# Seven stages of a transformer kernel put into two blocks, with each stage's first instructions placed inside the end of the stage ahead of it, and the key mask split over four row groups

**Trace summary.** One profiled execution on the slowest core, in us unless ns is written; L12 is line 12 of the kernel. 1 busy time (PEld: TensorE's weight loads), 2 busy tenths in 40 slices (PEclk: granted clock), 3 DMA queues, 4 the chain that ended last, 5 costly groups with the idle time before them and its releaser, 6 DMA issues. The chain is left out here.

```text
span 1268.1 us, 24927 instructions
## 1 busy us (share of the span) xinstructions
PE 1142.7 (90%) x9793; PEld 844.3 (67%) x9793; DVE 741.2 (58%) x1589; ACT 702.3 (55%) x1284; POOL 415.7 (33%) x601
## 2 busy tenths in 40 slices
PE   1879799699999999999998789979869997999998
PEld 0668357578888888888885556654536664466667
DVE  5858646455556556566561479974638994622224
ACT  2578541265666656666665256766346775644440
POOL 3200001133332323444444334421543532644441
PEclk9889799899999999999999899999979998999999
DMA  4500000100000000000000000000000000000000
GB/s 171 196 1 1 1 1 1 67 1 1 2 1 2 1 2 1 2 1 2 1 2 1 1 2 2 2 2 1 1 1 2 2 2 1 1 1 9 10 1 17
DMA packets 6529, 16.31 MB, mean 13 GB/s; under 512 B 1312, under 2 KB 3568, under 8 KB 5520
## 3 DMA queue, kind: packets, MB, share of 16 engines
q1 hardware_dynamic: 6416, 14.74, 3.2%
HBM read 13.69 MB, written 1.05 MB: 12 GB/s over the span
## 5 line engine op out<-in xcount | busy, mean ns | idle before, releaser
L1188 POOL TENSOR_TENSOR work<-work 128x1024 f32<-128x1024 f32 x64 | 121.3, 1896 | 275.8 <-DVE work L1281 275.8
L1268 DVE TENSOR_REDUCE work<-psum 128x8 f32<-128x1024 f32 x64 | 78.0, 1219 | 95.5 <-PE psum L1077 95.5
L1211 ACT ACTIVATE work<-work 128x1024 f32<-128x1024 f32 x64 | 67.4, 1053 | 98.3 <-DVE work L1272 98.3
L1279 DVE TENSOR_REDUCE work<-work 128x8 f32<-128x1024 f32 x64 | 77.4, 1209 | 70.3 <-ACT work L1211 70.3
L1615 PEld LDWEIGHTS psum<-w_down,work 128*128 128x128 f32 x768 | 99.5, 191 | 24.5 <-issue 22.0
L957 ACT ACTIVATE work<-psum 128x512 f32<-128x512 f32 x128 | 72.8, 596 | 62.5 <-PE psum L836 61.6
L1615 PE MATMUL psum<-w_down,work 128*128 128x128 f32 x768 | 100.6, 275 | 0.7 <-DVE x L1716 0.7
L995 DVE TENSOR_REDUCE work<-psum 128x8 f32<-128x1024 f32 x64 | 75.4, 1219 | 33.2 <-PE psum L822 33.2
L1708 DVE TENSOR_TENSOR work<-psum,big 128x512 f32<-128x512 f32 x69 | 47.3, 690 | 81.0 <-PE psum L1590 79.2
L836 PEld LDWEIGHTS psum<-ident,work 128*128 128x128 f32 x512 | 56.5, 141 | 43.1 <-issue 27.9
L1272 DVE TENSOR_TENSOR work<-psum,work 128x1024 f32<-128x1024 f32 x64 | 78.4, 1225 | 6.4
(11 more groups left out here) (336 smaller groups left out, 2646.0 us busy)
## 6 DMA issues: line engine op xcount, KB each, us to landing
x<-in_x SPq DMA_DIRECT2D x1, 1024.0 KB, 4.9
ctx_tok<-in_ctx SPq DMA_DIRECT2D x1, 1024.0 KB, 6.9
ctxt<-in_ctxt SPq DMA_DIRECT2D x1, 1024.0 KB, 10.5
mask<-in_mask SPq DMA_DIRECT2D x1, 1024.0 KB, 7.4
w_down<-in_down SPq DMA_DIRECT2D x1, 1024.0 KB, 6.6
ctx_tok<-in_g SPq DMA_DIRECT2D x1, 1024.0 KB, 5.5
big<-in_u SPq DMA_DIRECT2D x1, 1024.0 KB, 7.5
out<-x SPq DMA_DIRECT2D x4, 256.0 KB, 2.2
```

The source lines that it names most:

```text
L1188: pool.tensor_tensor(prob[:, u % 2, h, :], prob[:, u % 2, h, :], rinv[:, u % 2, h].unsqueeze(2).broadcast_to([P, 8, P]), ALU.mult)\
L1211: act.activation(p, p, ACT.Exp).then_inc(S["exp"], 1)
L1268: dve.tensor_reduce(nmax[:, u % 2, h], s, AX.X, ALU.max, negate=True).then_inc(S["max"], 1)
L1279: dve.tensor_reduce(rsum[:, u % 2, h], prob[:, u % 2, h, :], AX.X, ALU.add).then_inc(S["sum"], 1)
```

**Old kernel.**

| what | value |
|---|---|
| median of 3 runs | 1268.76 us (1267.93 to 1269.71) |
| the profiled execution | 1269.89 us, span 1268.1 us |
| mean granted TensorE clock | 0.96 of full speed |
| TensorE (PE) busy | 1142.7 us, 90% of the span |
| VectorE (DVE) busy | 741.2 us, 58% |
| ScalarE (ACT) busy | 702.3 us, 55% |
| GpSimd (POOL) busy | 415.7 us, 33% |

**Computes.**

```python
# layer 0: attention over latents (n_ctx, n_lat, l0_*), then
x = x + g_xattn[0] * attention0(x, ctx, mask0)
x = x + g_ffn[0] * moe(layernorm(x), E=16, top=4, sigmoid router, 2 shared tiles)          # f0
# layer 1
x = x + g_xattn[1] * (two wide attentions, 16 heads of 64, ctx then itself)(layernorm(x))  # ab1
x = x + g_ffn[1] * (gelu(h @ W_fc' + b_fc) @ W_proj' + b_proj), h = layernorm(x)            # f1
# layer 2
s = (q @ k.T) * 8 ** -0.5 + where(mask2 == 0, big negative, 0)   # 16 heads of 8
x = x + g_xattn[2] * (softmax(s) @ v @ wo + bo)                                            # a2
x = x + g_ffn[2] * moe(layernorm(x), E=8, top=2, softmax router)                           # f2
# layer 3
s = (q @ k.T) * 8 ** -0.5 + mask3 * -1e9     # mask3 has one value per sequence and key
x = x + g_xattn[3] * (softmax(s) @ v @ wo + bo)                                            # a3
x = x + g_ffn[3] * moe(layernorm(x), E=32, top=6, gate and up, 1 shared tile)              # f3
def layernorm(x): return (x - mean(x)) / sqrt(var(x) + 1e-5)
```

**Patch.** The stages become two blocks, (f0, ab1) and (f1, a2, f2, a3, f3). Each engine's program of a stage is a generator that yields twice: once behind the instructions that may run inside the stage ahead, and once at the place near its end where the next stage's first instructions are put. Where those need the result of the stage ahead, they wait on its semaphores (`ready`, `added`, `over`). The first scores of an attention and the first two or three `up` matmuls of a feed-forward are such first instructions. f1 now scales its normalised tokens on ScalarE (`on_act`) and adds its bias group by group. The working memory for a feed-forward's tail moves to the end of the arena, and PSUM banks of the first projections and of the router change. The key mask of a3 is laid out on all 128 partitions, eight rows of each of three bf16 parts in every group of 32 rows, so that each of the four mask matmuls takes 32 rows in place of the same 96; a constant that GpSimd made for it is now made by VectorE at the start.

```diff
+    def stages(self, *makers):
+        self.own, made = [], []
+        for make in makers:
+            made.append(make(made[-1] if made else None))
+        with self.nc.Block() as block:
+            @block.tensor
+            def _(pe):
+                in_turn([one.tensor(pe) for one in made])
...
+def in_turn(programs):
+    for n, one in enumerate(programs):
+        if n == 0:
+            next(one)
+        next(one)
+        if n + 1 < len(programs):
+            next(programs[n + 1])
+        for _ in one:
+            raise AssertionError("a program yields twice")
...
-    def key_mask_rows(self, b):
-        return self.pick[:, b, :], self.mask3p[:, 0, :]
+    def key_mask_rows(self, b, g):
+        r = slice(32 * g, 32 * g + 32)
+        return self.pick[r, b % 8, :], self.mask3[r, b // 8 * P:(b // 8 + 1) * P]
...
@@ load_and_constants, GpSimd and VectorE @@
-            for part in range(3):
-                pool.wait_ge(ones, 8 + part)
-                pool.affine_select(out=k.pick[:, :, :], in_=k.pick[:, :, :], compare_op=ALU.not_equal,
-                                   fill=1.0, base=-32 * part, pattern=[[-1, NB], [0, P]],
-                                   channel_multiplier=1).then_inc(ones, 1)
...
+            dve.tensor_reduce(k.pick8[:, :], k.ident[:, :].rearrange("p (m j) -> p j m", j=8), AX.X, ALU.add)\
+               .then_inc(turned8, 1)
+            dve.wait_ge(turned8, 1)
+            dve.tensor_copy(k.pick[:, :, :], k.pick8[:, :].unsqueeze(2).broadcast_to([P, 8, P])).then_inc(conv, 1)
...
@@ small_head_attention, TensorE @@
+                prev.ready(pe, g)
                 mm = pe.matmul(out[:, :], wq[:, :], k.xnt[:, s], start=True, stop=True)
...
             for half in range(2):
                 if b:
                     pe.wait_ge(S["sub"], 2 * b - 1 + half)
+                elif half:
+                    prev.added(pe)
+                    pe.wait_ge(S["v"], 1)
                 for g in (2 * half, 2 * half + 1):
-                    lhs, rhs = mask_rows(b)
+                    lhs, rhs = mask_rows(b, g)
...
-            project(0, 2, bank[7])
+            project(0, 2, bank[3])
             pe.wait_ge(S["setup"], 1)
+            score(0)
+            yield
             for b in range(NB + 1):
-                if b < NB:
+                if 0 < b < NB:
                     score(b)
...
             out(NB - 1, filled(NB))
+            yield
             after.turn(pe, NB // 2 - 1)
...
@@ small_head_attention, ScalarE @@
+        for n, src in enumerate((bank[4], bank[5], bank[3])):
             act.wait_ge(S["proj"], n + 1)
             evict(0, n, src)
+        yield
...
@@ wide_attention, TensorE @@
-            for n in range(4):
-                fill(0, n, bank[4 + n])
+        for n, out in enumerate((bank[4], bank[5], bank[0], bank[1])):
+            fill(0, n, out)
+        score(0, 0)
+        score(0, 1)
+        yield
...
@@ feed_forward, TensorE @@
-                r.logits(pe)
-            for n in range(ahead):
+                r.logits(pe, prev, range(NG - 1))
+            for n in range(B):
+                up(n)
+            yield
+            if routed:
+                r.logits(pe, prev, range(NG - 1, NG))
+            for n in range(B, ahead):
                 up(n)
...
                     down(m - LAG)
+                if m == N - 1 + LAG:
+                    yield
                 if not last_sub and (g := tail_at(m, TURN)) is not None:
                     turn(g)
...
@@ feed_forward, ScalarE @@
+        for n in range(B):
+            activate(n)
+        yield
         if routed:
             r.scores(act)
-        for n in range(ahead):
+        for n in range(B, ahead):
...
+            if m == N - 1 + LAG:
+                yield
             if on_act and (g := tail_at(m, NORM)) is not None:
                 scale_group(g)
...
@@ build @@
+            def f1(prev):
+                return feed_forward(k, prev, "f1", 3, up1, ACT.Gelu, ahead=2, lags=(1, 3, 4), on_act=True,
+                                    bias=k.gated_bo[:, 3, :])
...
+            k.stages(f0, ab1)
+            k.stages(f1, a2, f2, a3, f3)
```

More of the change, by code:

```diff
@@ L1359, in __init__, with logits @@
                   ("logit", "st", "turn", "chain", "shift", "exp", "parts", "turn2", "comb")}
-    def logits(self, pe):
+    def logits(self, pe, prev, groups):
         k, S = self.k, self.S
-        for g in range(NG):
-            mm = pe.matmul(k.bank[7][32 * g:32 * g + 32, :], self.gate_w[:, :], k.xnt[:, g * GT:(g + 1) * GT],
-                           start=True, stop=True)
-        mm.then_inc(S["logit"], 1)
+        for g in groups:
+            if prev:
+                prev.ready(pe, g)
+            pe.matmul(k.bank[6][32 * g:32 * g + 32, :], self.gate_w[:, :], k.xnt[:, g * GT:(g + 1) * GT],
+                      start=True, stop=True).then_inc(S["logit"], 1)
     def turn(self, pe):
@@ new lines, in tensor, with up, select, down @@
+    def tensor(pe):
+        def up(n):
+            g, j = divmod(n, J)
+            tokens = slice(g * GT, (g + 1) * GT)
+            if prev and j == 0:
+                prev.ready(pe, g)
+            if n >= B:
+                pe.wait_ge(S["act"], n - B + 1)
+            pe.matmul(up_banks[n % B][:, :], tiles[j][0], k.xnt[:, tokens], start=True, stop=True)\
+              .then_inc(S["up"], 1)
+            if second:
+                if n >= 2:
+                    pe.wait_ge(S["second"], n - 1)
+                pe.matmul(bank[2 + n % 2][:, :], tiles[j][2], k.xnt[:, tokens], start=True, stop=True)\
+                  .then_inc(S["up2"], 1)
+        def select(n):
+            g, j = divmod(n, J)
+            if weighted[j]:
+                c = made(n) - 1
+                pe.wait_ge(r.S["comb"], g + 1)
+                if c >= 2:
+                    pe.wait_ge(S["made"], c - 1)
+                pe.matmul(bank[4 + c % 2][:, :], tiles[j][3], k.combt[:, g * GT:(g + 1) * GT],
+                          start=True, stop=True).then_inc(S["sel"], 1)
+        def down(n):
+            g, j = divmod(n, J)
+            if one_down:
+                if n % 2 == 0:
+                    return
+                pe.wait_ge(S["summed"], n // 2 + 1)
+                if j == 1 and g >= 2:
+                    pe.wait_ge(S["added"], g - 1)
+                for b in range(GB):
+                    mm = pe.matmul(y[g % 2][:, b * P:(b + 1) * P], h3[:, (n - 1) % H, b * P:(b + 1) * P], tiles[j][4],
+                                   start=j == 1 and b == 0, stop=j == J - 1, skip_group_check=True)
+                mm.then_inc(S["down"], 1)
+                return
+            if weighted[j]:
+                pe.wait_ge(S["made"], made(n))
+                h = h3[:, (made(n) - 1) % H, :]
+            else:
+                wait_ready(pe, n)
+                h = ring[n % R]
+            if j == 0 and g >= (1 if second else 2):
+                pe.wait_ge(S["added"], g if second else g - 1)
+            for b in range(GB):
+                mm = pe.matmul(y[g % 2][:, b * P:(b + 1) * P], h[:, b * P:(b + 1) * P], tiles[j][4],
+                               start=j == 0 and b == 0, stop=j == J - 1,
+                               skip_group_check=True)
+            mm.then_inc(S["down"], 1)
+        def turn(g):
+            pe.wait_ge(S["normed"], g + 1)
+            if g:
+                pe.wait_ge(S["kept"], g)
+            for b in range(GB):
+                mm = pe.transpose(turned[:, b * P:(b + 1) * P], xn[:, g % 2, b * P:(b + 1) * P],
+                                  k.ident[:, :])
+            mm.then_inc(S["turned"], 1)
+        if routed:
+            pe.wait_ge(k.late[{1: 0, 5: 2, 7: 3}[sub]], k.late_count[{1: 0, 5: 2, 7: 3}[sub]])
+            r.logits(pe, prev, range(NG - 1))
+        for n in range(B):
+            up(n)
+        yield
+        if routed:
+            r.logits(pe, prev, range(NG - 1, NG))
+        for n in range(B, ahead):
+            up(n)
+            if routed and n == B:
+                r.turn(pe)
+        if routed:
+            r.turn_back(pe, 0)
+        for m in range(N + LAG + TURN + 1):
+            if m + ahead < N:
+                up(m + ahead)
+            if m < N:
+                select(m)
+            if routed and 1 <= m < NG:
+                r.turn_back(pe, m)
+            if 0 <= m - LAG < N:
+                down(m - LAG)
+            if m == N - 1 + LAG:
+                yield
+            if not last_sub and (g := tail_at(m, TURN)) is not None:
+                turn(g)
+            if q is not None:
+                q.tensor(pe, m)
@@ new lines, in scalar, with activate, scale_group @@
+    def scalar(act):
+        def activate(n):
+            j = n % J
+            act.wait_ge(S["up"], n + 1)
+            wait_free(act, n)
+            act.activation(ring[n % R], up_banks[n % B][:, :], function,
+                           bias=tiles[j][1] if tiles[j][1] is not None else 0.0).then_inc(S["act"], 1)
+            if second:
```

(170 more changed lines are left out.)

1283 lines of the change are left out of this document (597 added, 686 removed).

**Outcome.** New time over old: 0.9679, so faster.

The kernel after takes 1227.91 us (median of 4 runs, 1227.5 to 1229.81), the kernel before 1269.24 us beside it (median of 4, 1267.93 to 1269.83). The ratio is 0.9679, 95% interval 0.9662 to 0.9695: 41 us less.

A forecast was written before the change was run, and what follows sets the result against it. TensorE was taken to bound the stages, serial chains the junctions between them. Terms 9+9.5-1+9.5+2+3.5+6.5-1.5 = 37.5 us off 1268.8 gave 1231, stated as 1232 us; range 1223 to 1244 in 8 of 10 cases.

The forecast's parts named there:

- main cause: Between stages, the next stage's opening serial chain runs inside the closing chain of the stage ahead, using TensorE's idle time.
- the key mask: In a3, four masks on side-by-side row groups take about 0.4 us, not 1.04; 6.5 us saved over 16 blocks.
- the junction of a2 and f2: At f2's start only early matmuls move into the 4.6 us gap, since routing ends last there; 2 us saved.
- that of a3 and f3: At f3's start only early matmuls move into the gap, since feed-forwards wait for all router logits; 3.5 us saved.
- The three attention starts: Earlier first projections and scores bring first row maxima forward: 9 us at ab1, 9.5 at a2, 9.5 at a3.
- f1's scaling on ScalarE: At the end of f1, scaling on ScalarE, which also evicts there, gives back about 1 us.
- The prediction's rival: At junctions, in-order queues hold back old roots and transposes as much as saved; about 1272 us, chance of slower 0.04.
- The failed step: In a3, VectorE is the next bound, so of 0.65 us saved a block only 0.4 comes through.
- The constants: At the kernel's start, constants moved to VectorE lengthen its serial chain there, costing 1.5 us.

**Why the prediction was right about the sum and wrong in several terms.**

It forecast 1232 us, from a sum of 37.5 us saved, and the kernel came to 1227.91. Its main cause holds. Of its terms two were too small (the key mask by 2.9 us, the junction of a2 and f2 by 1.8 to 2.8), one was too large (that of a3 and f3, by 1.6), one had the wrong sign, and losses of 5.9 us were not seen. That the sum came so close is in part luck, since these misses cancel.

- **Running the start of a stage inside the end of the one ahead is the main cause.** With only that order undone, in the same two blocks, the kernel took 1262.64 us, a ratio to the kernel before of 0.9925 against 0.9679: about 31 of the 41 us. With the seven blocks back as well it took 1266.64 us, a ratio of 0.9965, so the merging of blocks by itself is a small part. Before the change two serial chains stood one behind the other at each junction: VectorE idled 9.29 us ahead of ab1's first row maximum, and TensorE 5.86 us ahead of f0's last transposes. Now the projections and scores run in that gap, and the maximum follows f0's normalisation without a wait. The forecast left the clock out: 16 first projections of ab1, which took 3.50 us behind the idle time, take 1.95 now that TensorE doesn't idle there, and that is 1.55 of the 9.4 us saved at this junction.
- **The three attention starts were sized well.** Forecast were 9, 9.5 and 9.5 us; from the last or third addition of the feed-forward to the attention's first row maximum the traces give 9.4, 9.9 and 9.8. f1's scaling on ScalarE was to cost 1 us; between f1's first and third addition it cost 0.1 (14.45 to 14.56 us). Its cost behind the third addition is inside the 9.9, and no run puts the scaling back alone.
- **The prediction's rival, in-order queues that hold back the old stage's roots and transposes as much as they save, came in its mechanism but not in its price.** GpSimd's root for f1's last tokens starts 2.5 us after the statistics are ready, behind an operation of a2, where it took 0.1 us before. f1's last transposes start 9.2 us after its last addition for 5.8 before, and f2's 10.1 for 6.8. But a2's first maximum no longer waits for them: it stands at 717.16, the transposes of f1 at 720.12, and the time to the first maximum fell by 9.9 and 9.8 us all the same.
- **The key mask was mis-sized: 6.5 us were forecast, 9.4 came.** Four masks on four row groups took 0.39 us for 1.04, close to the 0.4 that was forecast. The failed step is the forecast that of each 0.65 us saved on a block's masks only 0.4 would come through before VectorE bounds the block. Before the change, thirteen blocks (from the addition at 958.93 to that at 1051.92) took 6.6 to 7.6 us each, 7.15 in the mean, and VectorE was busy 84.5 us in them, 6.50 a block. A block now takes 6.49 us. So VectorE's own work per block was the new period, and all of the 0.65 us came through. The forecast had read VectorE's busy 89.8 of 100 us for this bound and had not worked out the period from it. Also, the saving is to be taken from start to start (0.97 to 0.22 us ahead of the scores) and not from the spans. With the old mask put back alone a3 took 121.65 us in place of 111.23. The Trainium skill ("TensorE: Matmul & The Clock Gate", Measured speedup vs the span model) states 3.07 times for four tiles of 32 rows and 512 columns. Here the time from the first mask to the first score matmul fell 4.4 times (0.97 / 0.22), more than that figure, and what follows the masks are matmuls on row groups too.
- **The constants had the wrong sign.** 1.5 us, a figure for which no row was named, were to be lost when GpSimd's selects on a 96x2048 table became two operations of VectorE. The first normalisation began 0.27 us earlier instead, 12.26 for 12.53 us. The two operations cost 0.37 and 0.69 us, but a first operation of VectorE that had taken 1.58 us beside GpSimd's selects now takes 0.16 (rows in the last section).
- **The junction of a2 and f2 gave 4.8 us in this trace, not 2.** About 1.0 of it is clock: the stretch took 35.86 us at a granted clock of 1.00, and 36.89 at 0.95 in two kernels with the same f2 (the old mask put back; the routers of f0 and f3 taken first). 3.0 come from placing f2's first instructions inside a2: with the order undone the stretch took 39.93 us at 0.91 (before: 0.92). The last 0.7 are there with the order undone too, for the stretch took 40.66 before. ScalarE's own order changed too: before, the Silu activations of the first tiles stood between the router's scores and its exponential; now they are done before the scores come. VectorE waited 3.79 us for the exponential before and 0.78 after. But it waited only 0.78 with the order undone as well, so this wait by itself gives at most the 0.7 us. Which of the placed instructions the forecast undervalued stays open. The row of before, then that of after:

```profile
867.33 0.28 DVE L1453 TENSOR_REDUCE work<-work 128x16 f32<-128x128 f32 x1 [3.79 <-ACT work L1394]
```

```profile
848.19 0.29 DVE L1565 TENSOR_REDUCE work<-work 128x16 f32<-128x128 f32 x1 [0.78 <-ACT work L1506]
```

- **The junction of a3 and f3 gave 1.9 us, not 3.5.** The clock is most of the miss. With the old key mask put back, which leaves f3's program as it is, the same stretch ran at a granted clock of 1.00 and took 87.02 us; in the kernel after it ran at 0.98 and took 88.32, for 90.26 before. At full clock it is thus 3.2 us shorter than before. The forecast counted only the moved matmuls. TensorE still waits 1.45 us and 0.47 us for the last tokens, and runs the router's last matmuls at half clock behind them (two in 1.56 us, where six took 1.06). The matmuls that had covered the routing chain start earlier and run out earlier: TensorE waits 0.98 us for the chain's end. With the router's scores taken first that wait went, one table load fewer was made in each of the two stages, and two other waits of 0.86 and 1.25 us came; the last addition stood at 1223.51 us for 1223.47. f3's own stretch was 88.11 us for 88.32. So shortening the chain alone gives nothing there. The Trainium skill ("ScalarE: Activation LUTs", What ACT_TABLE_LOAD costs) states about 1283 ns for a load and 1380 ns more of drain. The loads here agree at 1.28 us. The drain is not seen and the measurement decides: in f0 an activation that ended at 146.29 us was followed by a load at 146.30 and the next activation at 147.59.
- **Losses that were not forecast.** 2.7 us lie between ab1's first maximum and f1's first addition. 1.3 of them are TensorE's clock at the start of f1, where the first ten matmuls took 6.29 us before and 7.57 after. The stretches of busy time (length, five engines' busy us, granted clock, DMA), of before and then of after:

```profile
684.70:690.00 5.30, 5.26 (x8) 2.05 (x9) 0.00 (x0) 3.34 (x4) 3.58 (x1) 0.70 0.00 2
```

```profile
678.50:686.00 7.50, 7.44 (x11) 3.02 (x12) 1.23 (x1) 4.03 (x5) 5.75 (x4) 0.59 0.01 2
```

  The granted clock is 0.70 in the first 5.3 us of f1 before and 0.59 in the first 7.5 us after (half clock is the 1.2 GHz level), behind an idle time of TensorE of 0.62 us then and 1.39 now. Why that idle time grew was not taken apart. Of the 1.8 us up to f0's end, 0.9 stands ahead of f0, where the program is unchanged but for the constants. The other 0.9 is f0's start, where nothing is gained because f0 has no stage ahead in its block, and it understates the loss. From f0's start to its first addition the kernel before took 45.42 us at a granted clock of 0.89 in the first 16 us. The kernel after took 46.32 at 1.00, and the same program in the kernels with the order undone and with the old mask took 47.72 and 48.14 at 0.91 and 0.88. So at a like clock f0's new start costs 2.3 to 2.7 us. The router's scores now come behind two Silu activations and a table load there, but that is not shown to be the cause: with the scores taken first the stretch took 48.97 us at 0.88, with TensorE waiting 0.69 and 1.25 us instead.

**What to carry to other kernels.**

Where a stage ends in a serial chain with the matmul engine idle, put the next stage's first work that doesn't need its result into every engine's list at that place; merging the blocks without that order gave only about 5 of 41 us here. A feed-forward whose router needs the last token gained less (1.9 and 4.8 us) than an attention whose first block is ready (9.4 to 9.9). When work leaves the busiest engine, add up the next engine's busy time over whole periods: 6.50 us a block here, and the new period came to 6.49. Before a single stretch of 1 or 2 us is explained by the order of instructions, compare its granted clock in the traces: the same program of f3 took 87.02 and 88.32 us at 1.00 and 0.98. A shorter wait is no gain by itself: the 3 us that VectorE no longer waits for f2's exponential came also where the stretch was only 0.7 us shorter.

**What was not expected of the hardware.**

An operation of VectorE on 128x1 elements took 1.58 us. It began while GpSimd ran the last of its three selects on a 96x2048 table, and ended when that select did. The timeline of the kernel before:

```profile
4.86 6.29 POOL L271 TENSOR_SCALAR_AFFINE_SELECT pick<-pick 96x2048 bf16<-96x2048 bf16 x3
...
9.58 1.58 DVE L288 TENSOR_TENSOR gbias<-gate,cols 128x1 f32<-128x1 f32 x1 [8.65 <-ACT gate L280]
```

In the kernel after, without these selects:

```profile
9.71 0.16 DVE L355 TENSOR_TENSOR gbias<-gate,cols 128x1 f32<-128x1 f32 x1 [8.79 <-ACT gate L347]
```

With the old mask and its selects put back it took 1.66 us (9.52 to 11.18), and the selects ended at 11.17. The Trainium skill ("SBUF — State Buffer", SBUF: two separate sides) states that VectorE with two operands from SBUF and a GpSimd operation that reads SBUF exclude each other for the whole instruction. The two traces with the selects agree: this operation has two operands from SBUF, and it took 1.58 and 1.66 us beside them for 0.16 without. No run here shows that an operation with one operand would not have waited.
